# New instruction orders, an earlier context load, one more gate product on GpSimd, and zero matmuls behind the first z transposes

### What is the reference?

```python
def fp4_quant_dequant(x):              # GRID: 0 .5 1 1.5 2 3 4 6
    xb = x.reshape(shape[:-1] + (shape[-1] // BLOCK, BLOCK))
    scale = jnp.max(jnp.abs(xb), axis=-1, keepdims=True) / 6.0
    scale = jnp.maximum(scale, jnp.float32(1e-12))
    xn = xb / scale
    idx = jnp.searchsorted(_MID, jnp.abs(xn))
    q = _GRID[idx] * jnp.sign(xn) * scale
    return q.reshape(shape)
def fp4_linear(x, w):
    return jnp.einsum('bsk,nk->bsn', fp4_quant_dequant(x), fp4_quant_dequant(w))
def xattn(hidden, visual):
    scores = jnp.einsum('bld,bvd->blv', hidden, visual)
    return jnp.einsum('blv,bvd->bld', softmax(scores), visual)
def ffn(x, w_gate, w_up, w_down):      # 256 -> 704 -> 256
    gate, y = fp4_linear(x, w_gate), fp4_linear(x, w_up)
    return fp4_linear(silu(gate) * y, w_down)
x = x + xattn(layernorm(x), ctx)
x = x + ffn(layernorm(x), w_gate, w_up, w_down)
```

### What does the change do?

The loads come in another order: the context's transpose third (it was sixth), the first pair's transposed rows fifth, the fourth weight piece sixth, the context's rows ninth. All the other lists are reordered. Gate times up of tile 6 moves from DVE, which read the up values from PSUM, to POOL, which needs them in SBUF, so ACT saves them first (`save_up(6, ...)`). TensorE gets a helper that waits until the transposed `z` of a pair has been copied out of the bank and then runs zero matmuls; it is called twice. The counts of zero matmuls elsewhere change as well, and their sum goes from 61 to 83.

```diff
-        GATED_ON_POOL = (1, 2, 3, 4, 5)
+        GATED_ON_POOL = (1, 2, 3, 4, 5, 6)
...
+            load_w(0)
             load_w(1)
-            load_w(0)
+            load_ctxT()
+            load_x(0)
             load_w(2)
-            load_x(0)
+            load_xT(0)
             load_w(3)
-            load_ctxT()
+            load_w(4)
             load_x(1)
-            load_xT(0)
+            load_ctx()
             load_x(2)
-            load_w(4)
+            load_xT(1)
             load_x(3)
-            load_xT(1)
-            load_ctx()
+            load_xT(2)
             load_w(5)
-            load_xT(2)
             load_xT(3)
...
@@ scalar engine: the up values of tile 6
             save_hT(1, 0)
-            silu_of_gate(5, 1)
-            save_up(5, 1)
             h_magnitude(4)
+            save_up(6, 1)
+            save_up(6, 0)
+            save_hT(1, 1)
+            silu_of_gate(6, 1)
             save_down(0)
...
@@ vector engine: tile 6 and the last tile
             h_block_max(5)
+            h_block_scale(5)
+            h_inverse(5)
             h_times_scale(3, 0)
-            h_block_scale(5)
-            gate_times_up(6)
-            h_inverse(5)
...
             h_times_scale(6, 1)
             h_times_scale(7, 0)
+            h_scale_low(7)
             h_exponent(5)
+            h_times_scale(7, 1)
             h_exponent(6)
+            add_down(5)
             h_exponent(7)
-            h_scale_low(7)
-            add_down(5)
-            h_times_scale(7, 1)
             add_down(6)
             add_down(7)
...
@@ tensor engine
+            def fill_behind_z(q, count):
+                pe.wait_ge(zT_saved, q + 1)
+                fill_idle(count)
...
-            fill_idle(20)
+            fill_idle(16)
             center_ctx()
-            fill_idle(6)
+            fill_idle(16)
             score(0)
-            fill_idle(4)
-            transpose_tops(0)
-            fill_idle(3)
+            fill_idle(7)
             transpose_probs(0)
             fill_idle(4)
+            mix(0)
+            fill_idle(1)
             score(1)
-            mix(0)
...
             mix(3)
+            fill_behind_z(0, 5)
             gate_and_up(1, 0)
             gate_and_up(1, 1)
             gate_and_up(1, 2)
+            fill_behind_z(0, 2)
             transpose_z(1)
             transpose_dn(0)
-            transpose_dn(1)
             gate_and_up(2, 0)
             gate_and_up(2, 1)
             gate_and_up(2, 2)
+            transpose_dn(1)
+            transpose_dn(2)
             gate_and_up(3, 0)
-            transpose_dn(2)
+            gate_and_up(3, 1)
             transpose_z(2)
-            gate_and_up(3, 1)
```

More of the change, by code:

```diff
@@ L536, in _ @@
             h_over_scale(2)
+            z_scale_high(3)
             z_scale_low(3)
+            gate_times_up(3)
+            h_scale_high(1)
+            gate_times_up(4)
             scale_times_exponent(1)
-            h_scale_high(1)
-            gate_times_up(3)
             h_scale_low(1)
-            gate_times_up(4)
-            out_factor(1)
             h_over_scale(3)
+            out_factor(0)
             h_scale_high(2)
             scale_times_exponent(2)
+            h_scale_low(2)
             h_over_scale(4)
[L548 to L556, removed]
+            out_factor(1)
             out_factor(2)
             out_factor(3)
+            gate_times_up(5)
+            gate_times_up(6)
+            scale_times_exponent(4)
+            h_scale_high(4)
+            h_over_scale(5)
+            h_scale_high(5)
+            h_scale_low(4)
             h_over_scale(6)
+            scale_times_exponent(5)
+            h_scale_low(5)
             add_down(0)
+            h_over_scale(7)
             out_factor(4)
-            add_down(2)
-            h_over_scale(7)
+            out_factor(5)
             add_down(1)
             add_down(3)
-            out_factor(5)
+            add_down(2)
             out_factor(6)
@@ L691, in _ @@
             sum_x(0, 0)
+            squares(0, 0, 0)
             sum_x(0, 1)
-            squares(0, 0, 0)
             squares(0, 0, 1)
             save_ctxT()
+            w_magnitude(1)
+            exps(0, 1)
+            exps(0, 0)
+            save_probsT(0)
             sum_x(1, 0)
-            w_magnitude(1)
             sum_x(1, 1)
@@ L738, in _ @@
             exps(3, 0)
+            normalise(1, 0)
             save_zT(0)
-            normalise(1, 0)
             normalise(1, 1)
+            save_attended(2, 0)
+            save_attended(2, 1)
             save_gu(4)
             save_gu(5)
+            save_probsT(3)
+            silu_of_gate(0, 1)
+            silu_of_gate(0, 0)
+            save_attended(3, 0)
+            save_attended(3, 1)
             squares(1, 2, 0)
             squares(1, 2, 1)
[L746 to L750, removed]
             z_magnitude(1)
-            save_attended(3, 1)
-            normalise(2, 1)
             squares(1, 3, 0)
             squares(1, 3, 1)
+            silu_of_gate(1, 0)
             save_up(1, 0)
-            silu_of_gate(1, 0)
+            normalise(2, 0)
+            normalise(2, 1)
             save_up(1, 1)
             silu_of_gate(1, 1)
+            save_zT(1)
             h_magnitude(0)
-            save_zT(1)
-            save_dn(0)
             normalise(3, 0)
             normalise(3, 1)
+            save_dn(0)
             z_magnitude(2)
+            save_up(2, 0)
             silu_of_gate(2, 0)
-            save_up(2, 0)
-            h_magnitude(1)
             save_up(2, 1)
             silu_of_gate(2, 1)
+            h_magnitude(1)
+            silu_of_gate(3, 0)
             save_dn(1)
-            silu_of_gate(3, 0)
+            save_dn(2)
+            save_zT(2)
             save_up(3, 0)
-            save_zT(2)
-            save_dn(2)
             save_up(3, 1)
@@ L1102, in _ @@
             w_block_max(0)
+            w_block_scale(0)
+            w_reciprocal(0)
             w_block_max(1)
-            w_block_scale(0)
             w_block_scale(1)
-            w_reciprocal(0)
             w_reciprocal(1)
             w_inverse(0)
+            w_over_scale(0)
+            w_round_up(0)
+            w_round_back(0)
             w_inverse(1)
-            w_over_scale(0)
             w_block_max(2)
-            w_round_up(0)
+            variance_plus_eps(0, 0)
+            w_block_scale(2)
+            w_reciprocal(2)
+            score_max(0)
+            w_inverse(2)
+            score_bias(0)
             w_block_max(3)
-            w_block_scale(2)
-            variance_plus_eps(0, 0)
+            w_round_up(1)
+            w_block_max(4)
             w_block_scale(3)
-            w_reciprocal(2)
+            w_round_back(1)
+            prob_inverse(0)
+            w_tops(0)
+            w_block_scale(4)
             w_reciprocal(3)
[L1119 to L1124, removed]
+            w_reciprocal(4)
+            variance_plus_eps(0, 1)
+            add_attention(0, 0)
             w_inverse(3)
-            variance_plus_eps(0, 1)
-            w_round_back(1)
-            w_block_max(4)
+            add_attention(0, 1)
             w_top_of_matrix(0)
-            prob_inverse(0)
-            w_block_scale(4)
+            score_max(1)
+            w_inverse(4)
+            w_top_exponent(0)
+            score_bias(1)
             w_round_up(2)
[L1133 to L1141, removed]
             w_exponent(0)
@@ L1144, in _ @@
             w_exponent_inverse(0)
+            w_round_back(2)
+            w_scale_high(0)
+            w_block_scale(5)
+            variance_plus_eps(0, 2)
+            score_max(2)
+            w_times_scale(0, 0)
+            variance_plus_eps(1, 0)
+            w_scale_low(0)
             prob_inverse(1)
-            w_block_scale(5)
-            w_scale_high(0)
+            w_times_scale(0, 1)
+            w_times_scale(1, 1)
             variance_plus_eps(0, 3)
-            score_max(2)
+            w_tops(1)
+            score_bias(2)
+            norm_shift(0)
+            w_times_scale(1, 0)
+            w_times_scale(2, 1)
             w_reciprocal(5)
-            variance_plus_eps(1, 0)
-            w_times_scale(0, 0)
-            w_times_scale(1, 0)
+            w_round_up(3)
+            w_top_of_matrix(1)
+            z_block_max(0)
             w_inverse(5)
[L1155 to L1162, removed]
             z_block_scale(0)
-            prob_inverse(2)
             w_round_back(3)
             z_inverse(0)
-            w_times_scale(0, 1)
+            score_max(3)
+            prob_inverse(2)
+            w_top_exponent(1)
+            z_over_scale(0)
+            variance_plus_eps(1, 1)
             z_scale_high(0)
-            z_over_scale(0)
-            w_times_scale(1, 1)
-            w_times_scale(2, 1)
+            w_times_scale(2, 0)
+            w_times_scale(3, 1)
+            w_times_scale(3, 0)
             z_round_up(0)
-            w_times_scale(3, 0)
```

(139 more changed lines are left out.)

75 lines of the change are left out of this document (35 added, 40 removed).

### Where does the old version spend its time?

The page is one execution under the profiler, slowest core; times in us unless marked ns, Lnnn a source line. Parts: engine busy times, 40 slices in busy tenths (PEclk is TensorE's granted clock), DMA queues, the critical chain, the costliest instruction groups (busy, mean ns, idle before and its releaser), DMA issues.

```text
span 106.9 us, 1995 instructions; the slowest of 8 cores (104.5 to 106.9 us)
## 1 busy us (share of the span) xinstructions
PE 89.9 (84%) x613; PEld 53.7 (50%) x613; DVE 90.9 (85%) x216; ACT 75.4 (71%) x171; POOL 63.0 (59%) x88
## 2 busy tenths in 40 slices
PE   5980699999899889179779799999997899978990
PEld 2320655666448645024535554556574468746870
DVE  1187827999999999999589999999999999999711
ACT  4015288999999999686797996994792286845530
POOL 6023554585930830879499979988940778790400
PEclk9999769999999999957999999999999999999999
DMA  2979996000000000000000000000000000004031
GB/s 72 235 229 299 320 306 228 2 3 0 9 0 0 0 0 0 0 0 0 6 3 0 0 0 0 3 6 0 0 3 0 6 0 0 0 34 169 5 143 49
DMA packets 2970, 5.69 MB, mean 53 GB/s; under 512 B 336, under 2 KB 720, under 8 KB 2960
## 3 DMA queue, kind: packets, MB, share of 16 engines
q1 hardware_dynamic: 2960, 5.57, 16.8%
HBM read 4.52 MB, written 1.05 MB: 52 GB/s over the span
## 4 chain that ended last, share of the span: by engine, by line
DVE 42%; PE 25%; issue 12%; DMA 8%; POOL 5%; ACT 3%; SPq 2%; DVEq 0%; POOLq 0%; ACTq 0%
DMA ctxT<-ctxT_dram 8%; DVE h_hl L1090 7%; DVE h_scale L1027 5%; PE gu_ps L1449 5%; PE down_ps L1323 5%; DVE h L1074 4%; PE gu_ps L1479 4%; DVE h_scale L1032 3%; PE mag_ps L1342 3%; DVE w_v L915 3%; DVE h_grid L1082 2%; PE gu_ps L1482 2%; PE mag_ps L1363 2%; DVE z_grid L1006 2%; DVE z L1001 2%
## 5 line engine op out<-in xcount | busy, mean ns | idle before, releaser
L1449 PE MATMUL gu_ps<-wgu,zT 128*128 128x512 f16 (+1 forms) x144 | 31.8, 375 | 4.6 <-DVE h L1022 3.5
L1449 PEld LDWEIGHTS gu_ps<-wgu,zT 128*128 128x128 f16 x144 | 13.8, 100 | 19.7 <-issue 6.6
L1323 PE MATMUL down_ps<-idle_load 128*128 128x512 f16 x61 | 18.0, 433 | 1.2 <-DVE idle_load L1101 1.2
L427 POOL TENSOR_TENSOR h<-h,h_inv 128x704 f32<-128x704 f32 x8 | 12.9, 1615 | 6.7 <-DVE h_inv L1036 6.6
L414 POOL TENSOR_TENSOR w_v<-w_v,w_inv 128x704 f32<-128x704 f32 (+3 forms) x5 | 9.1, 1821 | 8.4 <-DVE w_inv L860 8.4
L666 ACT ACTIVATE hT<-hT_ps 128x640 f16<-128x640 f16 (+1 forms) x16 | 11.4, 753 | 3.7 <-PE hT_ps L1460 3.7
L399 POOL TENSOR_TENSOR ln_rstd<-ln_vareps,minus_half 128x2 f32<-128x2 f32 x8 | 6.3, 786 | 9.8 <-DVE ln_vareps L827 9.7
L1323 PEld LDWEIGHTS down_ps<-idle_load 128*128 128x128 f16 x61 | 6.5, 112 | 8.5 <-issue 4.2
L640 ACT ACTIVATE silu<-gu_ps,gu_exp 128x256 f32<-128x256 f32 (+1 forms) x16 | 8.6, 550 | 2.9 <-PE gu_ps L1449 2.9
L1479 PE MATMUL down_ps<-wd,hT 128*128 128x256 f16 x55 | 10.4, 274 | 0.0
L435 POOL TENSOR_TENSOR h<-up,silu 128x704 f32<-128x704 f32 x5 | 8.8, 1753 | 1.7 <-ACT silu L640 1.4
(11 more groups left out here) (131 smaller groups left out, 216.2 us busy)
## 6 DMA issues: line engine op xcount, KB each, us to landing
x_in<-x_dram SPq DMA_DIRECT2D x4, 256.0 KB, 8.9
xT_in<-xT_dram SPq DMA_DIRECT2D x4, 256.0 KB, 9.1
out_dram<-x SPq DMA_DIRECT2D x3, 256.0 KB, 2.0
w_v<-w_dn_dram SPq DMA_DIRECT2D x2, 352.0 KB, 9.1
w_v<-w_gu_dram SPq DMA_DIRECT2D x2, 256.0 KB, 3.5
w_v<-w_gu_dram SPq DMA_DIRECT2D x1, 512.0 KB, 6.5
w_v<-w_gu_dram SPq DMA_DIRECT2D x1, 384.0 KB, 7.8
out_dram<-x SPq DMA_DIRECT2D x2, 128.0 KB, 1.7
```

Source lines behind the costliest of these rows:

```text
L427: pool.tensor_tensor(v, v, over_h_blocks(h_inv[:, n]), ALU.mult).then_inc(h_v_ready[n], 1)
L1323: pe.matmul(down_ps[:], idle_load[:, 0:P], idle_load[:], start=True, stop=True)
L1449: last = pe.matmul(gu_ps[:, a * P:b * P], zT[q][:, t, zh, c, :], wgu[:, wh, c, a * P:b * P], start=(i == 0), stop=(i == len(steps) - 1))
```

### How long did it take before?

| | |
|---|---|
| time, median of 2 runs | 109.38 us (108.45 to 110.31) |
| the profiled execution's own time | 108.67 us |
| its span on the slowest core | 106.9 us (cores: 104.5 to 106.9) |
| PE busy | 89.9 us, 84% |
| DVE busy | 90.9 us, 85% |
| ACT busy | 75.4 us, 71% |
| POOL busy | 63.0 us, 59% |
| zero matmuls | 61 |
| gate times up of one tile on DVE (L1022) | 0.94 us |
| gate times up of one tile on POOL (L435) | 1.75 us, mean of five |

### What was predicted before the run?

The prediction took VectorE (DVE) to bound the kernel. Start -1.5, middle -1.1, tile 6 -0.9 and tail -0.5 us made -4.0 us; with 1 us taken back for new waits it forecast 106.4 us, range 104.4 to 109.2.

### Did it help?

The kernel now needs 7.8% less time.

| | before | after |
|---|---|---|
| time, median | 110.75 us (108.45 to 112.4, 10 runs) | 101.11 us (100.65 to 103.78, 11 runs) |
| ratio | | 0.9225, 95% interval 0.9164 to 0.9286 |
| profiled execution, own time | 108.67 us | 100.6 us |
| its span, slowest core | 106.9 us | 98.8 us |
| spans of its cores | 104.5 to 106.9 us | 97.8 to 98.8 us |

A forecast was written before the change was run, and what follows sets the result against it.

The forecast's parts named there:

- DVE bounds this kernel: Whole kernel: DVE is busy for 90.9 of 106.9 us, so time falls only where DVE idles or sheds work.
- flat +1 us for new waits: Whole kernel: nearly every list is new, so in-order queues, above all POOL, may gain waits; 1 us taken back.
- Start, -1.5 us: Start: context loaded third is centered some 4 us sooner; third weight piece lands about 1 us later; -1.5 us.
- Middle, -1.1 us: Before tile 1's products: five zero matmuls fill TensorE's idle time and may hold the clock; -1.1 us.
- Tile 6, -0.9 us: Tile 6: its gate product, 0.94 us of DVE, becomes a POOL product and two ACT copies; -0.9 us.
- Tail, -0.5 us: Tail: last tile's low product no longer stands behind an addition of 0.48 us and its 0.16 us wait; -0.5 us.
- The strongest way to the other side: Late weight pieces and POOL's tile 6 path open DVE waits of 1.5 us or more each, clock unheld: 110.5 us.

### Why was the forecast wrong?

The stretches meant here are cut where both orders have done the same DVE work: the start up to the reading of the down weights' exponent, the middle up to the end of tile 0's rounding, the tiles up to the end of tile 7's, and the tail.

**The main cause.** That the kernel would become faster was right; that it became so by 8 us instead of 3 us has a cause that the forecast did not hold. Of 8.1 us on the slowest core, 4.75 us come from the stretch of the tiles, for which I had counted only the 0.9 us of tile 6's gate product. There fewer of DVE's instructions are held up until a POOL instruction beside them has ended. What they last longer than the shortest of their kind sums up to 6.3 us before and 1.5 us after in that stretch; the gate product of tile 6 takes another 0.94 us away. With the new lists in that part alone (tile 6's product moved too), the stretch fell from 41.35 to 36.65 us; with the new lists in the other part alone it stayed at 41.34 us. And in the changed kernel one needless POOL product made a 0.52 us DVE product last 2.00 us and the tail 1.1 us longer, while a POOL memset there did nothing.

This agrees with the Trainium skill, SBUF — State Buffer, sections "Who interferes with whom" and "SBUF: two separate sides": DVE and GpSimd share one pair of ports as an exclusive lock, held for the whole instruction; a DVE tensor_tensor with both inputs in SBUF meets only GpSimd instructions that read SBUF, and `tensor_reduce` never contends on trn2. The rows here agree on each: 2.00 us beside a product, 0.52 us beside a memset, and block maxima of 0.95 to 0.99 us in every row of both profiles, also beside POOL products.

How much of the 4.75 us is collisions and how much tile 6 is not separated: added up, the two are 4.8 and 0.94 us, but DVE's busy time in the stretch fell by 4.9 us only (40.87 to 35.96 us), and TensorE, now busy for 35.68 of 36.60 us, takes part in the bound. No run moved the one without the other.

**"DVE bounds this kernel", busy for 35.62 of 36 us.** Right as a fact, and the step that failed was the next one: the time was to fall only where DVE idles or sheds work, so its busy time was taken for its own work, which a new order could not reduce. By the count above, 9.0 us of DVE's 90.9 us were time held up by POOL. The only term for all those reordered lists was a flat +1 us for new waits. It should have been a gain: the stretch of the tiles gave 3.8 us beyond the 0.94 us of tile 6.

**Start, -1.5 us.** The context, loaded three places earlier, was to spare DVE a wait of 1.90 us, less what a later weight piece takes back. The mechanism was right, the size too small: 2.9 us on the slowest core, 2.8 us on the median one, and still 2.0 us if one takes the longest of five profiles with the same new start (37.07 to 37.94 us against 39.89 us). That piece did come later (its maxima start at 11.01 us instead of 8.16 us), but DVE's total wait for the gate and up pieces was 4.5 us against 4.7 us. What the term lacked was the clock: before, TensorE idled 4.14 us for the context, and 12 to 16 us ran at 0.60. Five of the eight cores lost their clock there and took 39.7 to 40.7 us for the start; the three that kept it took 38.2 to 38.4 us, 1.2 us more than the median afterwards, but TensorE had also waited less there (2.1 to 2.7 us against 3.1 to 4.4 us). Zero matmuls alone bring back 1.0 us of the median core's start, little more than the spread of the profiles. The early context is indispensable to the new lists: with the old loads under them the start took 44.20 instead of 37.07 us.

**Middle, -1.1 us.** Zero matmuls were to hold the clock for tile 1's products. About right: 0.8 us. Zero matmuls alone gave 0.5 us in the kernel before, where all eight cores lost their clock at that place; in the changed kernel the seven behind `z` are worth 1.3 to 1.4 us, but only on cores whose clock would fall, two of eight in one execution.

**Tile 6, -0.9 us.** The term was mis-sized for this order: with tile 6 back on DVE the tiles took 42.62 instead of 36.59 us, since TensorE's list now needs `gu_ps` before DVE comes to that product. In the old order, with DVE doing it, TensorE waited 0.59 us for it. So, with DVE's product at that place of its list, the move is a condition of the new TensorE list more than a saving of 0.94 us.

**Tail, -0.5 us.** Wrong: the tail lost 0.4 us. DVE's last product, of tile 7's values and the low part of their scale, did get ahead of an addition and ends at 91.64 us, 1.7 us behind the last rounding instead of 2.7 us. But from that rounding to the end it takes 6.72 us instead of 6.35 us, as TensorE still has down products and transposes of earlier tiles ahead of the last (60 matmuls and 6.20 of 6.72 us, before 57 and 5.84 of 6.35 us). The product was never what TensorE waited for: before, it ended at 101.04 us and TensorE came to its transposes at 101.65 us; now it ends at 91.64 us and TensorE comes to them at 93.58 us.

**"The strongest way to the other side"**, DVE waits of 1.5 us from late weight pieces and from POOL's path for tile 6, did not come. After the start DVE's longest wait is 0.3 us until the tail.

**The slowest of eight.** The chance that a core loses its clock in the start was left out of the sum, and the slowest core counts: in the profiled execution before, the three cores with a mean clock of 0.984 (half speed once, behind the wait ahead of tile 1's products) span 104.5 to 104.6 us, and the five with 0.968 (once more, in the start) 106.0 to 106.9 us. Afterwards all are between 97.8 and 98.8 us. With zero matmuls alone the old kernel took 107.3 to 107.9 us against 108.5 and 110.0 us.

### What carries over to other kernels?

A DVE at 99% is not thereby a DVE at its own work: compare each instruction with the shortest of its kind, and where one is longer, look whether it ends with a POOL instruction. Then move the reading POOL work beside DVE's reductions and its instructions on PSUM, which kept their length here, instead of beside products and scalings whose inputs are all in SBUF. And compare two orders between places where the same set of work is done; a mark inside a reordered stretch was off by 0.8 us here. When a load moves forward, its lists and its zero matmuls have to move with it: the new lists with the old loads lost 7.1 us at the start.

### What did the runs show of the hardware?

- A DVE instruction held up by POOL is shown as busy, with no wait: 0.17 us became 0.97 us, 0.46 to 0.52 us became 2.00 us, each ending with POOL's instruction or, for a longer one, 0.4 us behind it.
- Whether POOL reads counts, not whether it is busy: beside a POOL memset of 0.95 us a DVE product of two SBUF tiles kept its 0.52 us, beside a POOL product it took 2.00 us. This was run for that one kind of DVE instruction. And not every span recorded for POOL holds: beside a POOL instruction on 128x2 values with a recorded 1.07 us (L399 before, at 35.02 us) two DVE products of two SBUF tiles kept 0.42 us.
- The one that starts first keeps its length. POOL's product, begun 0.16 us behind a DVE product, took 1.88 us instead of 1.52 us.
- The clock falls per core. In one execution of the kernel without the zero matmuls behind z, TensorE idled 1.34 us on all eight cores; two dropped to half speed behind it, and six kept the clock. Behind 2.89 us all eight dropped in the kernel before. The Trainium skill, TensorE: Matmul & The Clock Gate, Part 1, says that throttled is the default and activity releases it. The rows agree in so far as many drops here follow idle time of TensorE (4.14 us, 2.89 us, 3.77 us, 3.33 us and 1.34 us), and in the changed kernel's profiled execution, where its longest idle time between two matmuls was 0.91 us, the clock stayed at 1.0 until the last matmul.
- Idle time does not explain every drop. In the kernel with the old start and the new rest one core fell to half speed from 20.4 to 30.7 us after TensorE had been busy for 4.11 of 4.40 us. What set that off is not shown.
